# A two-layer graph-attention kernel: adjacency mask turned by DMA, mean subtraction on GpSimd, h1T_hi from PSUM, and a new instruction order

## Chip, core and metric

One core of a Trainium2 chip runs the whole program. The metric is the device time of one execution in microseconds (us). The kernel before takes 394.47 us (median of 3 runs, 393.83 to 396.22).

## What is computed

64 graphs of 128 nodes, 256 features each. Cut to what matters, the reference is:

```python
h = max(layernorm(x), 0)                     # per node, over 256 features
def gat(h, W, a_src, a_dst, bias, concat):   # one attention layer
    xl = (h @ W).reshape(B, N, H, F)
    asrc, adst = einsum(xl, a_src), einsum(xl, a_dst)
    e = leaky_relu(asrc[:, :, None] + adst[:, None], 0.2)
    e = where(adj > 0 or diagonal, e, -1e9)
    p = softmax(e, axis=source)
    return einsum(p, xl) (heads concatenated, or their mean) + bias
h1 = elu(gat(h, W1, ..., concat=True))       # 4 heads of 128
out = x + gat(h1, W2, ..., concat=False)     # 1 head of 256
```

## The kernel before

There is no loop over tiles on the chip. Each of the five engines (PE, ACT, DVE, POOL, SP) has a `body(t)` that is unrolled for t from `FIRST` to `LAST`. A line `b = t + 19` in it says which graph b an instruction treats in step t, so the order of the `if` blocks and their offsets are an order written out by hand: a software pipeline some 20 graphs deep, in which each engine treats every stage once per round, each stage for another graph. Engines are in step by semaphores alone (`wait` before, `then_inc` behind), and most tiles have two buffers (`q = b % 2`). Four graphs make a group g (G = 4): `x`, `adj` and the mask come once per group.

Stages of a graph, with the lines that the prediction speaks of:

- Layernorm: `bn_stats` and `bn_aggr` (L661, L686) on DVE, once per group `rstd` by two small instructions on POOL (L253, L257). DVE subtracts the mean: `hn` (L581).
- PE turns `hn` (`p_hT`, L507). ACT takes `hT_hi` from it (relu, L393), DVE the remainder `hT_lo` (L604). PE multiplies with W1 in high and low parts (L519, L537). DVE scales by rstd and adds the bias: `xl` (L621), 512 features and 4 + 4 attention columns.
- SP writes the 4 source columns of `xl` to `a_scr` in HBM (L173), waits for them and reads them back broadcast over all partitions: `arow` (L168), 512 numbers in the order source, head.
- Mask: DVE makes `neg_mask` for four graphs (bf16, 0 or a large negative number, L701). PE turns it by four transposes into `p_mask` (L451) and ACT copies it to `maskT` (L378).
- POOL adds `arow` and `maskT`: `zpre` (L288), kept in the order source, head. ACT adds the destination column and applies leaky relu head by head: `z` (L340), four instructions that read `zpre` with a step of four numbers, 16 bytes. DVE takes the maximum over sources (`minus_top`, L645), ACT the exponential with its sum (`e`, L324), DVE the reciprocal (L612), POOL the product `prob` (L279).
- PE turns `prob` (L460), ACT copies it (`probT`, L360), PE multiplies with `xl` into `p_o1` (L434). ACT takes the exponential `elu_exp` (L354), DVE makes `h1T` from it and `p_o1` (L651), then `h1T_hi` as a cast of `h1T` (L574). POOL makes `h1T_lo` (L296).
- Layer 2: PE multiplies with W2 (L497, L528), DVE adds the bias (`xl2`, L590), POOL, PE (L550) and ACT (L331) make a row of source terms per group. PE adds mask and row in `p_o2` (L485, L486), ACT `z2` (L371), DVE the maximum (L628), ACT `e2` (L386), PE turns it (L475), DVE copies it (`e2T`, L694), PE makes the output (L467), DVE scales it and adds x (`result`, L677), SP stores it.

Two waits matter below. `hn` on POOL or DVE waits for `p_hT` two graphs earlier, and PE's product into `p_o1` (one buffer) waits until the graph before has been read:

```python
wait(pe, "probT_ready", b + 1)
wait(pe, "h1T_ready", b)
```

Of the kernel before, what the change touches and what calls it, by code (L numbers as in the profile page):

```python
# [5 lines left out]
def preln_gat_residual_kernel(nc: bass.Bass, x, adj, W1, att_src1, att_dst1, b1, W2, att_src2, att_dst2, b2, out):  # L6
# [19 lines left out]
    MS = 4  # L26
# [6 lines left out]
    with ctx:  # L33
# [6 lines left out]
        def sem(name):  # L40
# [82 lines left out]
            "maskT_done", "maskT_ready", "zpre_ready",  # L123
# [22 lines left out]
        def by_source(ap):  # L146
            return ap.rearrange("p (s a) -> p s a", a=H)

        FIRST, LAST = -59, 179
# [4 lines left out]
        def _(sp):  # L154
# [8 lines left out]
            def body(t):  # L163
                b = t - 55
# [5 lines left out]
                b = t - 54  # L170
                if graph(b):
                    wait(sp, "xl_ready", b + 1)
                    sp.dma_start(a_scr[b], xl[:, b % XS, 0, FEAT:XW]).then_inc(S[f"acol_out{b % 4}"], 16)  # L173
                b = t - 71
                if graph(b):
                    wait(sp, "result_ready", b + 1)
                    sp.dma_start(out[b], result[:, b % 4]).then_inc(S[f"stored{b % 4}"], 16)
                if t % G == 0 and group((t - 48) // G):
                    g = (t - 48) // G
                    if g >= 1:  # L180
                        wait(sp, "mask_ready", g - 1)
                        load_adj(g)
                if t % G == 2 and group((t - 38) // G):
                    g = (t - 38) // G
                    if g >= 2:
                        load_x(g)
# [24 lines left out]
        def _(pool):  # L211
# [57 lines left out]
            def body(t):  # L269
                if t == 106:  # L270
                    w1_low()
                if t == 109:
                    w2_products()
                b = t - 113
                if graph(b):
                    q = b % 2
                    wait(pool, "rden_ready", b + 1)
# [3 lines left out]
                b = t - 111  # L281
                if graph(b):
                    g, c = b // G, b % G
                    q = b % 2
                    wait(pool, f"arow_in{b % 4}", 16 * (b // 4 + 1))
                    wait(pool, "maskT_ready", g + 1)
                    wait(pool, "z_ready", b - 1)
                    pool.tensor_tensor(by_source(zpre[:, q]), by_source(arow[:, b % 4]),  # L288
                                       maskT[:, g % MS, c].unsqueeze(2).to_broadcast([128, N, H]), ALU.add)\
                        .then_inc(S["zpre_ready"], 1)  # L290
                b = t - 115
                if graph(b):
# [22 lines left out]
        def _(act):  # L315
            def body(t):
                b = t + 19
# [9 lines left out]
                if t % G == 1 and group((t + 11) // G):  # L327
                    g = (t + 11) // G
                    wait(act, "rows2_done", g + 1)
                    wait(act, "score2_done", G * (g - 1))  # L330
                    act.activation(rows2[:, g % 2], p_rows2, ACT.Copy).then_inc(S["rows2_ready"], 1)  # L331
                b = t + 20
                if graph(b):
                    q = b % 2
                    wait(act, "zpre_ready", b + 1)
                    wait(act, "e_ready", b - 1)
                    wait(act, "top_ready", b - 1)
                    for a in range(4):
                        its = slice(a * 128, (a + 1) * 128)
                        last = act.activation(z[:, q, its], by_source(zpre[:, q])[:, :, a], ACT.Prelu, bias=xl[:, b % XS, 1, FEAT + a:FEAT + a + 1],  # L340
                                              alpha=SLOPE)
                    last.then_inc(S["z_ready"], 1)
                if t == -27:
                    act.wait_ge(S["w1T_done"], 1)
                    act.activation(w1T[:, 0], p_xl[:, 0, :], ACT.Copy).then_inc(S["w1T_ready"], 1)
                if t == -20:
                    act.wait_ge(S["w2_att"], 2)
                    act.activation(w2_hi[:], w2[:], ACT.Copy).then_inc(S["w2_hi_ready"], 1)
                b = t + 17
                if graph(b):  # L350
                    q = b % 2
                    wait(act, "o1_done", b + 1)
                    wait(act, "h1T_ready", b - 1)
                    act.activation(elu_exp[:, q], p_o1[:, :], ACT.Exp, bias=minus_one[:, :]).then_inc(S["eexp_ready"], 1)  # L354
                b = t + 18
                if graph(b):
                    q = b % 2
# [44 lines left out]
        def _(pe):  # L402
# [24 lines left out]
            def body(t):  # L427
# [10 lines left out]
                if t == -59:  # L438
                    w1_turn()
# [299 lines left out]
```

## Time and profile before

| | us |
|---|---|
| median of 3 runs | 394.47 |
| the profiled execution's own time | 393.87 |
| its span, first to last instruction | 392.0 |
| PE busy | 360.4 (92%) |
| ACT busy | 348.2 (89%) |
| DVE busy | 325.6 (83%) |
| POOL busy | 258.3 (66%) |

Busy time counts an instruction from its start to its end. Instructions of PE and ACT overlap their predecessors, so the time that one costs an engine which never waits is the distance from its start to the next start, and not its duration. Between 200 and 240 us PE, ACT and DVE are all busy for over nine tenths; at the end of the span only the last stages are left. The granted TensorE clock is 0.978 of 2.4 GHz over the span.

### The profile page before, as it was taken

How to read it: one execution, taken by the hardware profiler on the slowest of the kernel's cores; microseconds unless marked ns; L12 is line 12 of the kernel's file. 1: busy time of each engine (PE TensorE's matmuls, PEld its weight loads, DVE VectorE, ACT ScalarE, POOL GpSimd, SP SyncE). 2: the span in 40 equal slices, each digit the busy share in tenths (PEclk: the TensorE clock that was granted, in tenths of full speed). 3: DMA queues.
4: the chain of work that ended last, by engine and by line, in shares of the span. 5: the costliest groups of instructions: out<-in, count | busy, mean ns of one | idle time of the engine just before them, and what ended most of it. 6: DMA issues, size and time to landing. Idle time of an engine off the chain costs nothing. (4 is left out here: it accounts for less than half of the span.)

```text
span 392.0 us, 10421 instructions
## 1 busy us (share of the span) xinstructions
PE 360.4 (92%) x2865; PEld 341.0 (87%) x2865; DVE 325.6 (83%) x923; ACT 348.2 (89%) x1188; POOL 258.3 (66%) x308
## 2 busy tenths in 40 slices
PE   4788799999999999999999999999999999977954
PEld 4667799999999999999999999999999999967832
DVE  1867988888999898998989998989999898767732
ACT  2139999999999999999999999999999999999431
POOL 4516778777676868585876767686858678675400
PEclk9999899999999999999999999999999999999975
DMA  6754453534444444535454434453523343330111
GB/s 206 236 132 85 112 132 84 111 81 108 101 107 116 100 124 98 132 97 125 109 133 111 115 101 108 113 98 70 110 74 91 83 82 79 74 80 29 54 54 54
DMA packets 46408, 40.25 MB, mean 103 GB/s; under 512 B 11912, under 2 KB 38160, under 8 KB 46352
## 3 DMA queue, kind: packets, MB, share of 16 engines
q1 hardware_dynamic: 46336, 39.60, 41.7%
q8 instruction: 23, 0.38, 0.4%
q14 instruction: 33, 0.27, 0.4%
q10 hardware_dynamic: 16, 0.00, 0.0%
HBM read 31.07 MB, written 8.52 MB: 101 GB/s over the span
## 5 line engine op out<-in xcount | busy, mean ns | idle before, releaser
L296 POOL TENSOR_TENSOR h1T_lo<-h1T,h1T_hi 128x512 fp32r<-128x512 f32 x64 | 84.3, 1317 | 86.6 <-DVE h1T_hi L574 86.6
L340 ACT ACTIVATE z<-zpre,xl 128x128 f32<-128x128 f32 x256 | 129.3, 761 | 0.0
L324 ACT ACTIVATE e<-z,minus_top 128x128 f32<-128x128 f32 x256 | 115.3, 645 | 1.1 <-DVE minus_top L645 1.0
L324 ACT ACTIVATION_READ_ACCUMULATOR e<-z,minus_top 128x1 f32 x256 | 92.2, 445 | 0.0
L434 PE MATMUL p_o<-probT,xl 128*128 128x128 f32 x512 | 69.4, 279 | 4.7 <-DVE h1T L651 4.7
L288 POOL TENSOR_TENSOR zpre<-arow,maskT 128x512 f32<-128x512 f32 x64 | 69.5, 1086 | 6.4 <-DMA arow<-a_scr 6.4
L645 DVE TENSOR_REDUCE minus_top<-z 128x4 f32<-128x512 f32 x64 | 43.9, 686 | 32.5 <-ACT z L340 31.6
L497 PE MATMUL p_xl<-w_hi,h1T_hi 128*128 128x258 f32 x256 | 69.6, 303 | 0.0
L279 POOL TENSOR_TENSOR prob<-e,rden 128x512 f32<-128x512 f32 x64 | 66.5, 1039 | 4.6 <-DVE rden L612 4.6
L434 PEld LDWEIGHTS p_o<-probT,xl 128*128 128x128 f32 x512 | 63.4, 194 | 5.4 <-ACT probT L360 5.4
L497 PE MATMUL p_xl<-w_lo,h1T_hi 128*128 128x258 f32 x256 | 64.4, 283 | 0.0
L354 ACT ACTIVATE elu_exp<-p_o,minus_one 128x512 f32<-128x512 f32 x64 | 59.0, 922 | 2.4 <-PE p_o L434 2.3
L519 PE MATMUL p_xl<-w_hi,hT_hi 128*128 128x260 f32 x256 | 58.7, 312 | 2.3 <-DVE xl L621 1.2
L360 ACT ACTIVATE probT<-p_turn 128x512 f32<-128x512 f32 x64 | 53.3, 832 | 0.0
L519 PE MATMUL p_xl<-w_lo,hT_hi 128*128 128x260 f32 x256 | 53.2, 290 | 0.0
L393 ACT ACTIVATE hT_hi<-p_hT 128x256 fp32r<-128x256 f32 x64 | 37.1, 579 | 16.8 <-PE p_hT L507 16.8
L621 DVE SCALAR_TENSOR_TENSOR xl<-p_xl,rstd,b_all 128x520 f32<-128x520 f32 x64 | 47.5, 742 | 3.8 <-PE p_xl L537 3.4
L497 PEld LDWEIGHTS p_xl<-w_lo,h1T_hi 128*128 128x128 f32 x256 | 48.5, 189 | 0.0
L497 PEld LDWEIGHTS p_xl<-w_hi,h1T_hi 128*128 128x128 f32 x256 | 48.3, 189 | 0.1
L467 PE MATMUL p_o<-xl,e2T 128*128 128x256 f32 x128 | 41.4, 406 | 7.0 <-DVE e2T L694 6.8
L371 ACT ACTIVATE z<-p_o,xl 128x128 f32<-128x128 f32 x64 | 38.8, 607 | 9.3 <-PE p_o L486 9.3
L651 DVE SCALAR_TENSOR_TENSOR h1T<-elu_exp,p_o 128x512 f32<-128x512 f32 x64 | 43.4, 678 | 1.5 <-ACT elu_exp L354 1.3
(84 smaller groups left out, 861.2 us busy)
## 6 DMA issues: line engine op xcount, KB each, us to landing
arow<-a_scr SPq DMA_DIRECT2D x64, 256.0 KB, 4.1
out_dram<-result SPq DMA_DIRECT2D x64, 128.0 KB, 3.3
xs<-in_x_dram SPq DMA_DIRECT2D x15, 512.0 KB, 5.5
adj_raw<-in_adj_dram SPq DMA_DIRECT2D x16, 256.0 KB, 4.6
a_scr<-xl SPq DMA_DIRECT2D x64, 2.0 KB, 2.8
arow<-in_L_gnn_W_dram SPq DMA_DIRECT2D x2, 256.0 KB, 3.2
w<-in_L_gnn_W_dram SPq DMA_DIRECT2D x1, 512.0 KB, 7.1
xs<-in_x_dram SPq DMA_DIRECT2D x1, 384.0 KB, 5.1
```

What stands on the lines that cost most here:

```text
L279: pool.tensor_tensor(slots(prob[:, q]), slots(e[:, q]), rden[:, q].unsqueeze(2).to_broadcast([128, 4, 128]), ALU.mult)\
L288: pool.tensor_tensor(by_source(zpre[:, q]), by_source(arow[:, b % 4]), maskT[:, g % MS, c].unsqueeze(2).to_broadcast([128, N, H]), ALU.add)\
L296: pool.tensor_tensor(h1T_lo[:, q], h1T[:, q], h1T_hi[:, q].bitcast(fp32), ALU.subtract)\
L324: last = act.activation(e[:, q, its], z[:, q, its], ACT.Exp, bias=minus_top[:, q, a:a + 1], accum_out=den[:, q, a:a + 1])
L340: last = act.activation(z[:, q, its], by_source(zpre[:, q])[:, :, a], ACT.Prelu, bias=xl[:, b % XS, 1, FEAT + a:FEAT + a + 1], alpha=SLOPE)
L354: act.activation(elu_exp[:, q], p_o1[:, :], ACT.Exp, bias=minus_one[:, :]).then_inc(S["eexp_ready"], 1)
L360: act.activation(probT[:, q], p_turn[:, :], ACT.Copy).then_inc(S["probT_ready"], 1)
L434: mm = nc.tensor.matmul(p_o1[:, h * 128:(h + 1) * 128], xl[:, b % XS, h // HALF, (h % HALF) * F:(h % HALF + 1) * F], probT[:, q, h * 128:( ...
L497: nc.tensor.matmul(p_xl2[:, 0:YW], h1T_hi[:, q, h * 128:(h + 1) * 128], w[:, h, :], start=(h == 0 and n == 0), stop=False)
L519: nc.tensor.matmul(p_xl[:, half, 0:XW], hT_hi[:, q, c, :], w[:, c, half, :], start=(c == 0 and n == 0), stop=False)
L621: dve.scalar_tensor_tensor(out=xl[:, b % XS], in0=p_xl[:, :, 0:XW], scalar=rstd[:, g % 3, c:c + 1], in1=b1_all[:], op0=ALU.mult, op1=ALU.a ...
L645: dve.tensor_reduce(minus_top[:, q], slots(z[:, q]), AX.X, ALU.max, negate=True).then_inc(S["top_ready"], 1)
```

## The change

The changed kernel does four things, and has a new order on all engines.

- The mask is turned by a transposing DMA on SP, once per four graphs, from `neg_mask` straight into `maskT`, with 6 buffers in place of 4. PE's four transposes and ACT's copy are gone. `neg_mask` is freed by the DMA.
- `hn` is computed on POOL in place of DVE.
- `h1T_hi` is computed on DVE from `elu_exp` and `p_o1`, by the same operation as `h1T`, in place of a cast of `h1T`. PE's next product into `p_o1` waits for `h1T_hi` instead of `h1T`.
- `zpre` is stored in the order head, source: POOL reads `arow` with a step of four numbers, and ACT reads `zpre` without a step.

```diff
-    MS = 4
+    MS = 6
-        FIRST, LAST = -59, 179
+        FIRST, LAST = -9, 110
...
+                if t % G == 1 and group((t - 29) // G):
+                    g = (t - 29) // G
+                    wait(sp, "mask_ready", g + 1)
+                    wait(sp, "score2_done", G * (g - MS + 1))
+                    wait(sp, "zpre_ready", G * (g - MS + 1))
+                    sp.dma_start(maskT[:, g % MS], neg_mask[:, g % 2].rearrange("p c n -> p (c n)"), transpose=True)\
+                      .then_inc(S[f"maskT_in{g % 2}"], 16)
...
+                    wait(pool, "mv_ready", b + 1)
+                    wait(pool, "hT_done", b - 1)
+                    pool.tensor_scalar(hn[:, q], xs[:, b * D:(b + 1) * D], mean_var[:, g % 3, c, 0:1], None,
+                                       ALU.subtract).then_inc(S["hn_ready"], 1)
...
-                    pool.tensor_tensor(by_source(zpre[:, q]), by_source(arow[:, b % 4]),
-                                       maskT[:, g % MS, c].unsqueeze(2).to_broadcast([128, N, H]), ALU.add)\
+                    pool.tensor_tensor(slots(zpre[:, q]), arow[:, b % 4].rearrange("p (s a) -> p a s", a=4),
+                                       maskT[:, g % MS, c].unsqueeze(1).to_broadcast([128, 4, 128]), ALU.add)\
...
-                        last = act.activation(z[:, q, its], by_source(zpre[:, q])[:, :, a], ACT.Prelu, bias=xl[:, b % XS, 1, FEAT + a:FEAT + a + 1],
+                        last = act.activation(z[:, q, its], zpre[:, q, its], ACT.Prelu, bias=xl[:, b % XS, 1, FEAT + a:FEAT + a + 1],
...
-                    act.activation(maskT[:, g % MS], p_maskT, ACT.Copy)\
-                       .then_inc(S["maskT_ready"], 1)
...
-                    wait(pe, "h1T_ready", b)
+                    wait(pe, "h1T_hi_ready", b)
...
-                        mm = nc.tensor.transpose(p_maskT[:, c, :], neg_mask[:, g % 2, c, :], ident_bf[:, :])
-                    mm.then_inc(S["maskT_done"], 1)
...
-                    dve.tensor_copy(h1T_hi[:, q], h1T[:, q]).then_inc(S["h1T_hi_ready"], 1)
+                    wait(dve, "eexp_ready", b + 1)
+                    wait(dve, "h1T_lo_ready", b - 1)
+                    wait(dve, "xl2_done", b - 1)
+                    dve.scalar_tensor_tensor(out=h1T_hi[:, q], in0=elu_exp[:, q], scalar=1.0, in1=p_o1[:, :],
+                                             op0=ALU.min, op1=ALU.max).then_inc(S["h1T_hi_ready"], 1)
```

The offsets of all other blocks are new too. `result` stood 9 rounds behind `p_o1` (b = t + 8 on DVE, b = t + 17 on PE) and now stands 11 behind it (b = t - 37 and b = t - 26).

What stands in a row on ACT in a round with a mask copy in the middle of the program, before (names as in the program, `e2` and `z2` are those of layer 2):

```order
L340 ACTIVATE z<-zpre,xl 128x128 x4
L354 ACTIVATE elu_exp<-p_o1,minus_one 128x512
L360 ACTIVATE probT<-p_turn 128x512
L371 ACTIVATE z2<-p_o2,xl2 128x128
L378 ACTIVATE maskT<-p_mask 128x512
L386 ACTIVATE e2,den2<-z2,minus_top2 128x128
L393 ACTIVATE hT_hi<-p_hT 128x256
L324 ACTIVATE e,den<-z,minus_top 128x128 x4
L331 ACTIVATE rows2<-p_mask 128x128
```

And a round of ACT now, in the same part of the program:

```order
L340 ACTIVATE z<-zpre,xl 128x128 x4
L358 ACTIVATE e2,den2<-z2,minus_top2 128x128
L366 ACTIVATE elu_exp<-p_o1,minus_one 128x512
L371 ACTIVATE rows2<-p_mask 128x128
L379 ACTIVATE e,den<-z,minus_top 128x128 x4
L387 ACTIVATE hT_hi<-p_hT 128x256
L396 ACTIVATE probT<-p_turn 128x512
L404 ACTIVATE z2<-p_o2,xl2 128x128
```

The copy of the mask is gone, and `e` of a graph now stands two instructions behind `z` of the same graph, where it stood a round behind it.

DVE in a round with `neg_mask` now (`xl<-p_xl,b_all` of 258 columns is `xl2`, the `rden` of 128x1 is that of layer 2):

```order
L567 COPY e2T<-p_o 128x128
L573 SCALAR_TENSOR_TENSOR hT_lo<-p_hT,hT_hi 128x256
L581 TENSOR_REDUCE minus_top<-z 128x4
L587 TENSOR_REDUCE minus_top<-z 128x1
L605 SCALAR_TENSOR_TENSOR neg_mask<-adj_raw,off_diag_neg 128x512
L616 BN_STATS stats<-xs 128x6
L628 RECIPROCAL rden<-den 128x1
L639 TENSOR_TENSOR xl<-p_xl,b_all 128x258
L647 BN_AGGR mean_var<-stats 128x2
L653 SCALAR_TENSOR_TENSOR h1T<-elu_exp,p_o 128x512
L661 SCALAR_TENSOR_TENSOR h1T_hi<-elu_exp,p_o 128x512
L668 RECIPROCAL rden<-den 128x4
```

Between `minus_top` and `h1T_hi` of a round seven instructions stand now, `neg_mask` among them once in four rounds; `hn` is gone from this queue and stands on POOL between `prob` and `zpre`.

SP around a transposing DMA in the middle of the program, now (before, the queue held the same rows without the second, and `arow` ahead of the store to `a_scr` of the next graph):

```order
L164 DMA a_scr<-xl 128x4
L175 DMA_TRANSPOSE maskT<-neg_mask 128x4x128
L184 DMA out_dram<-result 128x256
L189 DMA arow<-a_scr 128x512
L153 DMA xs<-in_x_dram 128x4x256
```

The transposing DMA stands between the store of a graph's columns and their broadcast load, so both it and its wait for `neg_mask` are ahead of one `arow` in four.

## Rows read from the trace of the kernel before

**Rows 1.** Stretches: busy us of PE, PEld, DVE, ACT, POOL; PE clock, DMA share, GB/s.
```profile
200.00:240.00 40.00, 39.48 (x333) 38.14 (x332) 36.93 (x110) 40.00 (x144) 28.09 (x35) 1.00 0.48 118
...
340.00:360.00 20.00, 15.27 (x122) 13.99 (x121) 13.24 (x39) 20.00 (x74) 13.18 (x16) 1.00 0.26 61
```

**Rows 2.** Timeline of ACT, 203 to 227 us: start us, duration us, what.
```profile
204.45 0.85 ACT L360 ACTIVATE probT<-p_turn 128x512 f32<-128x512 f32 x1
...
207.36 2.06 ACT L340 ACTIVATE z<-zpre,xl 128x128 f32<-128x128 f32 x4
209.04 0.95 ACT L354 ACTIVATE elu_exp<-p_o,minus_one 128x512 f32<-128x512 f32 x1
209.61 0.86 ACT L360 ACTIVATE probT<-p_turn 128x512 f32<-128x512 f32 x1
...
225.74 0.91 ACT L360 ACTIVATE probT<-p_turn 128x512 f32<-128x512 f32 x1
```

**Rows 3.** Timeline of PE, 200 to 212 us; in brackets the idle time ahead.
```profile
199.75 0.64 PE L528 MATMUL p_xl<-w_hi,h1T_lo 128*128 128x258 f32 x4
...
204.90 0.65 PE L528 MATMUL p_xl<-w_hi,h1T_lo 128*128 128x258 f32 x4
...
207.20 0.40 PE L451 MATMUL p_mask<-ident_bf,neg_mask 128*128 128x128 bf16 x4 [0.28 <-DVE neg_mask L701]
...
210.73 0.65 PE L528 MATMUL p_xl<-w_hi,h1T_lo 128*128 128x258 f32 x4
```

**Rows 4.** ACT's instructions on tile z: duration ns least/median/most, first and last start.
```profile
L340 ACT ACTIVATE z<-zpre,xl x256: 503/734/1045, 26.3 to 356.2; 128x128 f32<-128x128 f32 x128
L324 ACT ACTIVATE e<-z,minus_top x256: 385/622/919, 30.5 to 359.4; 128x128 f32<-128x128 f32 x128
...
L371 ACT ACTIVATE z<-p_o,xl x64: 367/596/871, 72.4 to 382.1; 128x128 f32<-128x128 f32 x64
```

**Rows 5.** Groups of POOL: busy us, mean ns of one, idle us ahead.
```profile
L288 POOL TENSOR_TENSOR zpre<-arow,maskT 128x512 f32<-128x512 f32 x64 | 69.5, 1086 | 6.4 <-DMA arow<-a_scr 6.4
...
L279 POOL TENSOR_TENSOR prob<-e,rden 128x512 f32<-128x512 f32 x64 | 66.5, 1039 | 4.6 <-DVE rden L612 4.6
...
L235 POOL TENSOR_TENSOR w_lo<-arow,w_hi 128x1024 fp32r<-128x1024 f32 x1 | 2.4, 2350 | 2.4 <-ACT w_hi L363 2.4
...
L226 POOL TENSOR_SCALAR off_diag_neg<-ident 128x128 f32<-128x128 f32 x1 | 0.3, 348 | 0.1
```

**Rows 6.** Timeline of DVE, 200 to 212 us.
```profile
204.88 0.68 DVE L651 SCALAR_TENSOR_TENSOR h1T<-elu_exp,p_o 128x512 f32<-128x512 f32 x1
205.47 0.42 DVE L661 BATCH_NORM_STATS2 stats<-xs 128x6 f32<-128x256 f32 x1
...
207.06 0.42 DVE L574 CAST h1T_hi<-h1T 128x512 fp32r<-128x512 f32 x1
207.39 0.35 DVE L581 TENSOR_SCALAR hn<-xs,mean_var 128x256 f32<-128x256 f32 x1
207.66 0.42 DVE L590 TENSOR_TENSOR xl<-p_xl,b_all 128x258 f32<-128x258 f32 x1
```

**Rows 7.** neg_mask: durations ns (least/median/most); timeline near 39 us, DVE, then POOL.
```profile
L701 DVE SCALAR_TENSOR_TENSOR neg_mask<-adj_raw,off_diag_neg x16: 658/680/2498, 11.3 to 313.2; 128x512 bf16<-128x512 int32 x16
...
39.06 2.50 DVE L701 SCALAR_TENSOR_TENSOR neg_mask<-adj_raw,off_diag_neg 128x512 bf16<-128x512 int32 x1
...
38.64 2.38 POOL L247 TENSOR_TENSOR w_lo<-w,w_hi 128x1032 fp32r<-128x1032 f32 x1
```

**Rows 8.** DMA issues: count, KB each, median us from issue to landing.
```profile
arow<-a_scr SPq DMA_DIRECT2D x64, 256.0 KB, 4.1
...
a_scr<-xl SPq DMA_DIRECT2D x64, 2.0 KB, 2.8
```

**Rows 9.** Timeline of the late part, ACT and then DVE.
```profile
340.08 2.28 ACT L340 ACTIVATE z<-zpre,xl 128x128 f32<-128x128 f32 x4
...
354.94 2.26 ACT L340 ACTIVATE z<-zpre,xl 128x128 f32<-128x128 f32 x4
...
374.83 0.48 DVE L677 SCALAR_TENSOR_TENSOR result<-p_o,rden,xs 128x256 f32<-128x256 f32 x1 [1.26 <-ACT z L371]
...
377.02 0.48 DVE L677 SCALAR_TENSOR_TENSOR result<-p_o,rden,xs 128x256 f32<-128x256 f32 x1 [1.26 <-ACT z L371]
```

More of the change, by code:

```diff
@@ L169, in body @@
                       .then_inc(S[f"arow_in{b % 4}"], 16)
[L170 to L186, printed above, removed]
             for c in range(KC):
@@ L271, in body @@
+                if t % G == 2 and group((t - 38) // G):
+                    g = (t - 38) // G
+                    wait(pool, "xl2_ready", G * (g + 1))
+                    wait(pool, "rows2_done", g - 1)
+                    split(xl2[:, g % 3, :, DO], cols2_res[:, :], [cols2_part[:, g % 2, NP * p:NP * p + 4] for p in range(3)],
+                          3 * g, "cols2_step", "cols2_ready")
+                if t == 23:
                     w1_low()
-                if t == 109:
-                    w2_products()
@@ L277, in body @@
+                if t % G == 1 and group((t - 25) // G):
+                    g = (t - 25) // G
+                    layernorm_scale(g)
+                if t == 28:
+                    w2_products()
+                b = t - 30
+                if graph(b):
+                    q = b % 2
+                    if b == 0:
+                        pool.wait_ge(S["w2_att"], 2)
                     wait(pool, "rden_ready", b + 1)
@@ L326, in body @@
                     last.then_inc(S["e_ready"], 1)
[L327 to L332, printed above, removed]
+                b = t - 20
                 if graph(b):
                     q = b % 2
[L335 to L339, printed above, removed]
-                        last = act.activation(z[:, q, its], by_source(zpre[:, q])[:, :, a], ACT.Prelu, bias=xl[:, b % XS, 1, FEAT + a:FEAT + a + 1],
[L341 to L349, printed above, removed]
+                    wait(act, "hT_done", b + 1)
+                    wait(act, "xl_done", b - 1)
+                    act.activation(hT_hi[:, q], p_hT[:, 0:D].rearrange("p (n m) -> p n m", n=KC), ACT.Relu)\
+                       .then_inc(S["hT_hi_ready"], 1)
+                b = t - 26
                 if graph(b):
                     q = b % 2
[L352 to L357, printed above, removed]
+                    if b == 0:
+                        act.wait_ge(S["w2_att"], 2)
                     wait(act, "turn_done", b + 1)
@@ L427, in body @@
             def body(t):
-                b = t + 17
-                if graph(b):
-                    q = b % 2
-                    wait(pe, "probT_ready", b + 1)
-                    wait(pe, "h1T_ready", b)
-                    for h in range(H):
-                        mm = nc.tensor.matmul(p_o1[:, h * 128:(h + 1) * 128],
-                                              xl[:, b % XS, h // HALF, (h % HALF) * F:(h % HALF + 1) * F],
-                                              probT[:, q, h * 128:(h + 1) * 128], start=True, stop=True)
-                    mm.then_inc(S["o1_done"], 1)
@@ L488, in body @@
-                b = t + 16
-                if graph(b):
-                    q = b % 2
-                    if b == 0:
-                        pe.wait_ge(S["w2_lo_ready"], 1)
-                    wait(pe, "h1T_hi_ready", b + 1)
-                    wait(pe, "xl2_ready", b)
-                    for h in range(H):
-                        for n, w in enumerate((w2_hi, w2_lo)):
-                            nc.tensor.matmul(p_xl2[:, 0:YW], h1T_hi[:, q, h * 128:(h + 1) * 128], w[:, h, :],
-                                             start=(h == 0 and n == 0), stop=False)
```

479 lines of the change are left out of this document (249 added, 230 removed).

## The prediction

> **What bounds the kernel now.** I read the busy table by stretch first, then the timelines of ACT and PE in the middle, then the end. In the middle stretch ACT is busy 40.00 of 40 us, PE 39.48, DVE 36.93, POOL 28.09 [rows 1]. The timeline of ACT shows the period: four rounds, one group, run from the `probT` at 204.45 to that at 225.74, 21.29 us; a plain round is 5.16 (204.45 to 209.61) and one in four is longer by 21.29 - 4 x 5.16 = 0.65 us [rows 2]. That round holds the mask copy and `rows2`.
>
> PE runs at the same pace for a reason of its own. Its plain round is 204.90 - 199.75 = 5.15 us, with no idle time shown in it; the round with the mask is 210.73 - 204.90 = 5.83 [rows 3], 0.68 more, made of four short transposes and a wait for `neg_mask`. So two engines are full at once: what is taken from ACT alone gains nothing, and the change has to pay on both. It does: the mask copy and the transposes leave in the same round. PE's plain round of 5.15 is then the floor.
>
> Where ACT alone is full is the late part: between 340 and 360 us PE is busy 15.27 of 20 us and ACT 20.00 [rows 1], three rounds of ACT from one `z` to another take 354.94 - 340.08 = 14.86 us, 4.95 each [rows 9].
>
> **The change part by part.**
>
> *Mask by DMA.* Gone per group: ACT's copy, PE's four transposes and PE's wait. On PE that is 0.68 us. One small transpose per group (for `rows2`) stays; I give it 0.1 us. PE's group is then 4 x 5.15 + 0.1 = 20.7.
>
> *`z` without the step.* The least duration of one `z` is 503 ns, of one `e` (same size, from SBUF) 385, of one `z2` (leaky relu too, from PSUM) 367 [rows 4]. The three differ in what they read, and only `z` reads with a step, so leaky relu is not what is slow. I take 503 - 385 = 118 ns off each: 4 x 0.118 = 0.47 us of ACT per round. Four `z` take 209.04 - 207.36 = 1.68 us now [rows 2] and would take 1.21. ACT's round falls from 5.16 to 4.69, with `rows2` to some 4.75. Bounds: 0 to 0.54 (4 x 136 ns, to `z2`). ACT then has 0.4 us to spare per round, and this edit pays only where ACT alone was full.
>
> *`zpre` with the step.* POOL's read of `arow` now has the 16-byte step. No row shows POOL reading so. Nearest rows: 1.09 us now, and 2.35 for twice the elements [rows 5]; the lower bound is `prob`, 1.04. I take the price ACT pays per element, 118/128 = 0.92 ns, times 512 = 0.47 us: 1.55 us per `zpre`, between the ends and nearer the lower.
>
> The Trainium skill, GPSIMD Engine Reference, section "Performance pitfalls for Q7 kernels", speaks against this edit: reads of SBUF with a step over 8 bytes cost about 2.9 cycles per element where they would cost 1.9. By that, an estimate from the page, 512 x 1.0/1.2 GHz = 0.43 us would be added, and the sum would stay where it is; no run here shows it yet.
>
> *`hn` on POOL.* DVE loses 207.66 - 207.39 = 0.27 us per round [rows 6]. POOL gains an operation on 256 elements per partition: between 0.35 us (128 elements, one input) and 1.04 (512, two inputs) [rows 5]; I take 0.47, a little above the lower end as the row of its own kind. POOL's work per graph is now 28.09/(40/5.32) = 3.74 us [rows 1], since a graph takes 21.29/4 = 5.32; it becomes 3.74 + 0.47 + 0.47 = 4.68, bounds 4.04 to 6.04. Below 5.15, it stays covered, by PE's matmuls.
>
> *`h1T_hi` from PSUM.* The cast cost 207.39 - 207.06 = 0.33 us; the operation that makes `h1T` costs 205.47 - 204.88 = 0.59 [rows 6], so DVE gains 0.26, and with `hn` gone DVE's round is unchanged (-0.01). What gets tighter is a wait: PE's next product into `p_o1` waits for `h1T_hi`, 0.59 us behind `h1T`. Behind that product on PE stand all matmuls of the next round.
>
> *Waits of DVE on POOL.* At 39.06 `neg_mask` took 2.50 us where the median is 0.68: it ended only after POOL's `w2_lo` (38.64 + 2.38 = 41.02) [rows 7]. Beside a fuller POOL `neg_mask` will wait for the rest of one POOL instruction, 0 to 1.55 us, once per group.
>
> *DMA.* SP gets 16 transposing DMAs, each ahead of one `arow` in four. From the end of `xl` of a graph to its `minus_top` are some 3.3 rounds by the order now, 16.8 us; `zpre` 1.55 and `z` 1.3 have to fit, which leaves 13.9 us. The store to `a_scr` needs 2.8 us and the load of `arow` 4.1 [rows 8]; for the group's first graph SP waits for `neg_mask`, some 3.4 us behind `xl`, and issues three DMAs, 1.1 us. 3.4 + 1.1 + 4.1 = 8.6, so 5.3 us are left for the transposing DMA itself. The trace shows none; I take its cost as hidden (bounds: 0 and its excess over 5.3 us, per group). The page VectorE: DVE Perf Modes of the Trainium skill, section "The three transpose paths", has 1.31 us for a 128x128 block this way; four would be 5.2 us if they went one by one, an estimate that just fits, and no row here shows one.
>
> *Rounds at the end.* `result` stands 11 rounds behind `p_o1`, 9 before. At the end a round lasts from one `result` to the next, 377.02 - 374.83 = 2.19 us [rows 9]; two more are +4.4.
>
> *Start.* POOL waits 6.4 us for the first `arow` [rows 5]; part of that can be won, since `hn` no longer shares DVE's queue with the first `xl`. Against it, the products of W2 now stand ahead of the first `zpre` on POOL. I choose -2 us, bounds -5 and +3; for the fill up to some 90 us, where mask rounds stand too, another -1.5.
>
> **Sum.** Middle: some 245 us, 11.5 groups, from 21.29 to 20.75 (20.7 and 0.05 for waits): -6.2. Late part: five rounds, 0.47 each: -2.3. End +4.4, start -2, fill -1.5. Together -7.6: 393.87 - 7.6 = 386.3 us for the profiled execution, whose span is 392.0. The median of the runs is 0.6 above that execution, so the forecast is 387.0 (386.9 rounded).
>
> **Rivals.**
>
> *POOL becomes the bound (slower).* If the step doubles `zpre` to 2.35 us, POOL's graph is 3.74 + 1.26 + 0.47 = 5.47, above PE's 5.15 and above the 5.32 of now. It decides from `zpre` + `hn` = 2.5 us on, and costs more than before from 2.67. Price: 0.15 x 60 graphs = 9, the end 4.4, nothing won in start, fill and late part: 394.5 + 13.4 = 408. For it: no row of POOL with a step. Against it: ACT's price for the same step makes 1.55. Chance 0.13.
>
> *A late mask.* If a transposing DMA holds the queue 2 us beyond its 5.3, 15 groups pay 30 us: 417 with the rest of the sum. The first `zpre` of each group would wait for a DMA. Against it: POOL's wait for `arow` is 6.4 us in all, over 64 of them [rows 5]. Chance 0.05.
>
> *The gain is eaten by the new waits.* In a group's mask round DVE goes from `minus_top` through `neg_mask` (0.6 and up to 1.55 of waiting for POOL) to `h1T_hi`, for which PE now waits. If that loses PE 0.5 us per group, the period stays 21.25, the fill gains nothing, and start, late part and end cancel: 394. For it: rows 7. Against it: ACT has 0.4 us per round to run ahead with `z`, and DVE's round is not longer. Chance 0.22.
>
> *`z` gains nothing without the step*, so ACT stays at 5.16 a round: the group is 20.85, the late part gives nothing: 390. Chance 0.05.
>
> **How the numbers follow.** The forecast has 0.55; its own range is 380 (PE's round without any wait, start -5) to 391. Faster by over 1%, below 390.5, which is about what a measurement here can tell: 0.52 from the forecast, half of the last rival, 0.01 of the rest, about 0.56. Within 1%, 390.5 to 398.4: the eaten gain 0.22, 0.03 each of forecast and last rival, 0.27. Slower: POOL and DMA, 0.17. The range has to take in the eaten gain and the milder half of the POOL case: 379 to 401.
>
> **What would show it.** Right: four rounds of ACT take 20.7 to 20.9 us, ACT shows idle time while PE shows none, `z` is near 385 ns at least, `zpre` near 1.5 us, no wait for `maskT`, and `result` at the end has two more rounds. Wrong: POOL without idle time in the middle, PE waiting for `h1T_hi`, `hn` or `xl` in every group, or POOL and PE waiting for the transposing DMA.

## The result, and the profile after

The changed kernel takes 390.77 us (median of 4 runs, 390.33 to 391.26) against 394.36 us before (4 runs): a ratio of 0.9917, 95% interval 0.9889 to 0.9945. It is faster by 3.6 us, under 1%, where 7.5 us were forecast. The profiled execution took 390.88 us, its span is 389.1 us.

The busy table by stretch, columns as in [rows 1]:

```profile
200.00:240.00 40.00, 39.84 (x335) 38.73 (x334) 35.97 (x100) 37.21 (x140) 39.38 (x43) 1.00 0.52 124
340.00:360.00 20.00, 18.44 (x141) 16.30 (x140) 14.35 (x42) 17.75 (x67) 14.99 (x16) 1.00 0.22 61
```

ACT, full before, is busy 37.21 of 40 us. POOL has gone from 28.09 to 39.38. The groups on the page show who waits (busy us, mean ns of one, idle us ahead):

```profile
L340 ACT ACTIVATE z<-zpre,xl 128x128 f32<-128x128 f32 x256 | 81.8, 395 | 18.0 <-POOL zpre L289 17.8
L289 POOL TENSOR_TENSOR zpre<-arow,maskT 128x512 f32<-128x512 f32 x64 | 91.7, 1433 | 0.0
...
L322 POOL TENSOR_TENSOR prob<-e,rden 128x512 f32<-128x512 f32 x64 | 73.5, 1149 | 4.7 <-DVE rden L668 4.7
...
L280 POOL TENSOR_SCALAR hn<-xs,mean_var 128x256 f32<-128x256 f32 x64 | 60.0, 937 | 5.6 <-PE p_hT L462 3.1
```

`z` waits 17.8 us for `zpre`, and `zpre` never waits: POOL's queue always has work ready for it. Here are the rows of POOL over one group, and beside the long `prob` what DVE does:

```profile
206.87 1.04 POOL L322 TENSOR_TENSOR prob<-e,rden 128x512 f32<-128x512 f32 x1
207.89 0.92 POOL L280 TENSOR_SCALAR hn<-xs,mean_var 128x256 f32<-128x256 f32 x1
208.78 1.43 POOL L289 TENSOR_TENSOR zpre<-arow,maskT 128x512 f32<-128x512 f32 x1
210.16 1.31 POOL L308 TENSOR_TENSOR h1T_lo<-h1T,h1T_hi 128x512 fp32r<-128x512 f32 x1
211.43 0.26 POOL L257 TENSOR_SCALAR var_eps<-mean_var 128x4 f32<-128x4 f32 x1
...
212.78 1.04 POOL L322 TENSOR_TENSOR prob<-e,rden 128x512 f32<-128x512 f32 x1
...
216.07 0.19 POOL L265 CAST cols_part<-xl 128x4 bf16<-128x4 f32 x1
...
217.03 1.30 POOL L308 TENSOR_TENSOR h1T_lo<-h1T,h1T_hi 128x512 fp32r<-128x512 f32 x1
218.27 1.57 POOL L322 TENSOR_TENSOR prob<-e,rden 128x512 f32<-128x512 f32 x1
...
227.86 1.04 POOL L322 TENSOR_TENSOR prob<-e,rden 128x512 f32<-128x512 f32 x1
...
218.26 0.68 DVE L605 SCALAR_TENSOR_TENSOR neg_mask<-adj_raw,off_diag_neg 128x512 bf16<-128x512 int32 x1
```

From the `prob` at 206.87 to that at 227.86, four rounds later, POOL has no pause: 20.99 us. A round without the extra work of a group is, by the distance of starts, 1.02 (`prob`) + 0.89 (`hn`) + 1.38 (`zpre`) + 1.27 (`h1T_lo`), some 4.55; four make 18.2. Once per group come 1.35 for `rstd` (211.43 to 212.78), 0.96 for `cols_part`, the split of a column in high and low parts (216.07 to 217.03), and 0.54 by which the `prob` at 218.27 lasts longer while `neg_mask` runs on DVE.

The end has its two more rounds, [rows 9]:

```profile
384.22 0.48 DVE L691 SCALAR_TENSOR_TENSOR result<-p_o,rden,xs 128x256 f32<-128x256 f32 x1 [1.52 <-PE p_o L487]
384.62 0.28 DVE L567 COPY e2T<-p_o 128x128 f32<-128x128 f32 x1
386.37 0.48 DVE L691 SCALAR_TENSOR_TENSOR result<-p_o,rden,xs 128x256 f32<-128x256 f32 x1 [1.47 <-PE p_o L487]
```

### The profile page after: what moved, and what is told of

It reads as the page before. It is cut to its first block, busy times and chain, and to the rows that moved or that the text cites. A ratio compares the mean times of both kernels' runs of the same rounds, so it can differ in the third digit from the quotient of the medians.

```text
span 389.1 us, 10343 instructions
## 1 busy us (share of the span) xinstructions
PE 355.3 (91%) x2801; PEld 333.3 (86%) x2801; DVE 313.5 (81%) x859; ACT 317.9 (82%) x1172; POOL 341.9 (88%) x372
## 4 chain that ended last, share of the span: by engine, by line
POOL 35%; PE 32%; issue 15%; ACT 10%; DVE 4%; DMA 2%; POOLq 1%; SPq 1%; DVEq 0%; ACTq 0%
POOL prob L322 12%; POOL zpre L289 9%; POOL hn L280 8%; PE p_xl L528 6%; PE p_xl L454 6%; PE p_o L538 5%; ACT z L340 5%; PE p_o L487 3%; PE p_xl L516 3%; POOL h1T_lo L308 3%; PE p_turn L496 3%; PE p_xl L469 3%; ACT e L379 2%; DMA b_all<-in_L_gnn_b_dram 2%; PE p_hT L462 1%
## 5 line engine op out<-in xcount | busy, mean ns | idle before, releaser
L379 ACT ACTIVATE e<-z,minus_top 128x128 f32<-128x128 f32 x256 | 99.4, 395 | 1.7 <-DVE minus_top L581 1.5
L340 ACT ACTIVATE z<-zpre,xl 128x128 f32<-128x128 f32 x256 | 81.8, 395 | 18.0 <-POOL zpre L289 17.8
L289 POOL TENSOR_TENSOR zpre<-arow,maskT 128x512 f32<-128x512 f32 x64 | 91.7, 1433 | 0.0
L280 POOL TENSOR_SCALAR hn<-xs,mean_var 128x256 f32<-128x256 f32 x64 | 60.0, 937 | 5.6 <-PE p_hT L462 3.1
L379 ACT ACTIVATION_READ_ACCUMULATOR e<-z,minus_top 128x1 f32 x256 | 49.9, 195 | 0.0
L516 PE MATMUL p_xl<-w_hi,hT_lo 128*128 128x260 f32 x256 | 46.8, 305 | 0.0
L469 PE MATMUL p_xl<-w_hi,h1T_lo 128*128 128x258 f32 x256 | 46.3, 303 | 0.0
L366 ACT ACTIVATE elu_exp<-p_o,minus_one 128x512 f32<-128x512 f32 x64 | 43.5, 679 | 2.6 <-PE p_o L538 1.4
L691 DVE SCALAR_TENSOR_TENSOR result<-p_o,rden,xs 128x256 f32<-128x256 f32 x64 | 30.6, 478 | 18.4 <-ACT z L404 14.1
L454 PEld LDWEIGHTS p_xl<-w_hi,hT_hi 128*128 128x128 f32 x256 | 39.8, 192 | 6.4 <-ACT hT_hi L387 4.0
```

Source lines behind the costliest of these rows:

```text
L280: pool.tensor_scalar(hn[:, q], xs[:, b * D:(b + 1) * D], mean_var[:, g % 3, c, 0:1], None, ALU.subtract).then_inc(S["hn_ready"], 1)
L289: pool.tensor_tensor(slots(zpre[:, q]), arow[:, b % 4].rearrange("p (s a) -> p a s", a=4), maskT[:, g % MS, c].unsqueeze(1).to_broadcast([ ...
L340: last = act.activation(z[:, q, its], zpre[:, q, its], ACT.Prelu, bias=xl[:, b % XS, 1, FEAT + a:FEAT + a + 1], alpha=SLOPE)
L379: last = act.activation(e[:, q, its], z[:, q, its], ACT.Exp, bias=minus_top[:, q, a:a + 1], accum_out=den[:, q, a:a + 1])
L454: nc.tensor.matmul(p_xl[:, half, 0:XW], hT_hi[:, q, c, :], w[:, c, half, :], start=(c == 0 and n == 0), stop=False)
L469: mm = nc.tensor.matmul(p_xl2[:, 0:YW], h1T_lo[:, q, h * 128:(h + 1) * 128], w2_hi[:, h, :], start=False, stop=(h == H - 1))
```

## The experiments

The theory: POOL has become the bound, by the price of `hn` and by `prob`'s meeting with `neg_mask`. Its rivals: the new waits among DVE, PE and ACT; the transposing DMA; TensorE's own round. Each run is marked by the starts of `probT` of graphs 0, 8, 56 and 63 in its profiled execution, read to 0.1 us; "per four" is the stretch from 8 to 56 divided by 12 groups. The ratio is to the runs of the kernel before that were made beside it.

| kernel | median us | ratio (95%) | first `probT` | 0 to 8 | 8 to 56 (per four) | 56 to 63 | 63 to end |
|---|---|---|---|---|---|---|---|
| before | 394.4 | | 37.8 | 38.9 | 255.6 (21.30) | 31.7 | 28.0 |
| changed | 390.8 | 0.992 (0.989 to 0.995) | 34.3 | 39.0 | 252.4 (21.03) | 31.3 | 32.1 |
| mask2 | 391.9 | 0.994 (0.991 to 0.997) | 34.6 | 39.8 | 252.1 (21.01) | 31.3 | 31.4 |
| hn_dve | 393.2 | 0.997 (0.994 to 1.000) | 35.7 | 37.8 | 252.9 (21.07) | 31.7 | 31.7 |
| hn_tt | 385.5 | 0.977 (0.974 to 0.981) | 34.1 | 36.7 | 249.9 (20.83) | 31.4 | 31.4 |
| hn_imm | 398.0 | one run | 35.0 | 40.0 | 258.5 (21.54) | 31.3 | 31.4 |
| after_psum | 384.6 | 0.975 (0.971 to 0.979) | 35.9 | 37.8 | 248.0 (20.66) | 31.4 | 30.2 |
| tt_psum | 381.4 | 0.968 (0.963 to 0.972) | 36.1 | 36.4 | 246.9 (20.58) | 31.3 | 31.2 |
| dve_psum | 385.3 | 0.975 (0.969 to 0.980) | 36.5 | 37.3 | 247.2 (20.60) | 31.4 | 31.7 |
| z_head | 394.0 | 0.999 (0.997 to 1.002) | 34.4 | 38.8 | 253.0 (21.08) | 33.2 | 31.6 |
| b_z | 384.9 | 0.975 (0.972 to 0.979) | 37.0 | 38.6 | 249.2 (20.76) | 29.7 | 28.2 |
| b_mask | 388.1 | 0.983 (0.980 to 0.987) | 36.5 | 39.4 | 250.3 (20.85) | 31.3 | 28.4 |
| b_z_mask | 382.4 | 0.970 (0.967 to 0.973) | 36.4 | 39.6 | 246.8 (20.57) | 29.3 | 27.9 |
| b_all | 389.2 | 0.989 (0.984 to 0.994) | 35.1 | 43.0 | 250.7 (20.89) | 29.4 | 28.9 |
| b_full | 382.8 | 0.973 (0.968 to 0.978) | 35.2 | 39.9 | 246.7 (20.55) | 30.2 | 28.2 |
| b_best | 382.3 | 0.970 (0.966 to 0.974) | 34.7 | 41.1 | 246.7 (20.56) | 29.7 | 27.6 |

**mask2: the transposing DMA twice.**

```diff
                     sp.dma_start(maskT[:, g % MS], neg_mask[:, g % 2].rearrange("p c n -> p (c n)"), transpose=True)\
                       .then_inc(S[f"maskT_in{g % 2}"], 16)
+                    sp.dma_start(maskT2[:, g % 2], neg_mask[:, g % 2].rearrange("p c n -> p (c n)"), transpose=True)\
+                      .then_inc(S[f"maskT_in{g % 2}"], 16)
```

> The transposing DMA is issued twice per group, the second into a spare tile, and whoever waits for the mask waits for both. Theory (that DMA is hidden): group and time as in the changed kernel within 0.3 us per group, 390 to 393. Rival (the DMA or SP's queue lies on the path, through the arow behind it): each group pays the second transfer, 1.2 us of issue to 2.7 us, 14 to 40 us in all.

The middle is 252.1 us against 252.4, and the time, 1.1 us more, is in the theory's range. The DMA is hidden, even doubled.

**hn_dve: the mean subtraction back on DVE.**

```diff
-                    pool.tensor_scalar(hn[:, q], xs[:, b * D:(b + 1) * D], mean_var[:, g % 3, c, 0:1], None,
...
+                    dve.tensor_scalar(hn[:, q], xs[:, b * D:(b + 1) * D], mean_var[:, g % 3, c, 0:1], None,
```

> The mean subtraction hn goes back from GpSimd to VectorE (between the reciprocal rden and xl), all else as in the changed kernel. Theory (POOL is the bound of the middle, and hn at 0.92 us per graph is what makes it so): POOL falls from 5.26 to 4.33 us per graph and shows idle time; PE's own round is the next floor, so a group of four rounds falls from 21.03 to between 20.6 and 20.8 us, and over some 13 groups the time falls by 3.5 to 5.5 us against 390.8. Rival (the new waits among VectorE, PE and ACT set the period, through h1T_hi for which the next product into p_o1 waits): VectorE has 0.27 us more per round ahead of its h1T, the group stays at 21.0 or grows to 22.1, the time is 391 to 404. Rival (the transposing DMA): no change, 391.

Neither side had it right: POOL is idle again, yet the period stays. The numbers are the first rival's (21.07 and 393.2 us), but its cause is not seen: PE waits for `h1T_hi` 0.2 us in the whole run. Four of the 11 groups between 90 and 320 us have no long round and take 20.7 us; in the other seven one round takes 6.2 us. The tile view of `neg_mask` (least, median, most ns):

```profile
L597 DVE SCALAR_TENSOR_TENSOR neg_mask<-adj_raw,off_diag_neg x16: 677/1558/1782, 17.3 to 324.4; 128x512 bf16<-128x512 int32 x16
```

One of the long ones in the timeline, DVE first, then POOL:

```profile
197.37 1.76 DVE L597 SCALAR_TENSOR_TENSOR neg_mask<-adj_raw,off_diag_neg 128x512 bf16<-128x512 int32 x1
...
197.30 1.28 POOL L300 TENSOR_TENSOR h1T_lo<-h1T,h1T_hi 128x512 fp32r<-128x512 f32 x1
201.27 1.06 POOL L314 TENSOR_TENSOR prob<-e,rden 128x512 f32<-128x512 f32 x1 [2.70 <-DVE rden L660]
```

`neg_mask` starts 0.07 us behind `h1T_lo` and ends 0.55 us after it: it waits until `h1T_lo` is through, and everything behind it on DVE, `rden` for `prob` too, comes late. The runs scatter from 390.4 to 396.1.

**hn_tt and hn_imm: the form of `hn` on POOL.** hn_tt subtracts two tensors:

```diff
-                    pool.tensor_scalar(hn[:, q], xs[:, b * D:(b + 1) * D], mean_var[:, g % 3, c, 0:1], None,
-                                       ALU.subtract).then_inc(S["hn_ready"], 1)
+                    pool.tensor_tensor(hn[:, q], xs[:, b * D:(b + 1) * D],
+                                       mean_var[:, g % 3, c, 0:1].to_broadcast([128, D]), ALU.subtract).then_inc(S["hn_ready"], 1)
```

> hn stays on GpSimd, but as the subtraction of two tensors, the mean broadcast along the row, in place of a subtraction of a scalar per partition. Theory (the scalar per partition is what makes hn dear): hn falls from 0.93 to some 0.55 us, half of what prob takes for twice the elements; POOL's graph falls from 5.26 to 4.89 us, the group from 21.03 to 20.7, the time by 3 to 5 us. Rival (256 elements cost 0.9 us on GpSimd in any form): hn stays near 0.9, group and time unchanged.

hn_imm leaves the mean subtraction out:

```diff
-                    pool.tensor_scalar(hn[:, q], xs[:, b * D:(b + 1) * D], mean_var[:, g % 3, c, 0:1], None,
-                                       ALU.subtract).then_inc(S["hn_ready"], 1)
+                    pool.tensor_scalar(hn[:, q], xs[:, b * D:(b + 1) * D], 0.0, 0.0,
+                                       ALU.subtract, ALU.add).then_inc(S["hn_ready"], 1)
```

> hn on GpSimd with constants in place of the mean (0 is subtracted and 0 added: the mean subtraction is left out). A price by itself: if the scalar per partition is dear, hn falls from 0.93 to 0.45 to 0.55 us (0.348 us for 128 elements of the same form is the nearest row) and the group falls to 20.7; if it is the size, hn stays near 0.9.

The rows of `hn`, of the changed kernel, hn_tt and hn_imm:

```profile
L280 POOL TENSOR_SCALAR hn<-xs,mean_var x64: 916/928/1373, 10.8 to 324.9; 128x256 f32<-128x256 f32 x64
```
```profile
L280 POOL TENSOR_TENSOR hn<-xs,mean_var x64: 602/615/1066, 10.3 to 317.7; 128x256 f32<-128x256 f32 x64
```
```profile
L280 POOL TENSOR_SCALAR hn<-xs x64: 1059/1072/1527, 11.3 to 332.7; 128x256 f32<-128x256 f32 x64
```

The form with scalars is dear with a scalar per partition and without: two operations with constants cost more still, which neither side of hn_imm had. What the scalar per partition costs by itself stays open, as hn_imm has a second operation too. As a subtraction of two tensors `hn` takes 0.615 us. The middle follows: 4 x 0.144 = 0.58 us more work per group make 0.51 more period (hn_imm). On the way down the other cost comes back. In hn_tt POOL is busy 36.5 of 40 us, but now `neg_mask` is the one that waits, in 9 of 11 groups, and `h1T_lo` behind it waits for `neg_mask` (the tile view, then one of them in the timeline, DVE first, then POOL):

```profile
L605 DVE SCALAR_TENSOR_TENSOR neg_mask<-adj_raw,off_diag_neg x16: 679/1719/1757, 16.7 to 318.5; 128x512 bf16<-128x512 int32 x16
```
```profile
213.44 1.75 DVE L605 SCALAR_TENSOR_TENSOR neg_mask<-adj_raw,off_diag_neg 128x512 bf16<-128x512 int32 x1
...
213.20 1.44 POOL L289 TENSOR_TENSOR zpre<-arow,maskT 128x512 f32<-128x512 f32 x1
214.58 1.75 POOL L308 TENSOR_TENSOR h1T_lo<-h1T,h1T_hi 128x512 fp32r<-128x512 f32 x1
```

**tt_psum, dve_psum, after_psum: `neg_mask` with one input from PSUM.** The mask's constant is copied once to a free part of PSUM. `neg_mask` also moves two instructions later on DVE, and PE and DVE wait for one another where they share that bank; these were not tried by themselves, but the trace below settles the move.

```diff
-                                             in1=off_diag_neg[:, :].unsqueeze(1).to_broadcast([128, G, N]),
+                                             in1=p_off[:, :].unsqueeze(1).to_broadcast([128, G, N]),
```

> hn as the subtraction of two tensors on GpSimd, and neg_mask reads off_diag_neg from PSUM (copied there once) in place of SBUF; it stands two instructions later on VectorE. Theory (neg_mask and a GpSimd instruction that meet wait for one another because both of its inputs come from SBUF): neg_mask takes 0.7 us in all groups where it took 1.7 us in 9 of 11, no GpSimd instruction is stretched beside it, the group falls from 20.9 to 20.7, the time by 1 to 3.5 us below that of the kernel with hn alone changed (385.5). Rival (it is the 32-bit integers it reads or the bf16 it writes): durations, group and time stay as with hn alone changed.

> hn on VectorE and neg_mask with one input from PSUM. Theory (the rounds of 6.2 us, one in 7 of 11 groups with hn on VectorE, are neg_mask's wait for a GpSimd instruction, and not the longer round of VectorE): no such rounds are left, every group takes 20.7 us, and the time falls below the changed kernel's 390.8 by 3 to 5 us. Rival (VectorE's own round is too long with hn in it): rounds over 5.5 us remain and the time is 389 or more.

> The changed kernel with hn on GpSimd as it is (0.93 us), and only neg_mask's second input read from PSUM. Theory (GpSimd's own work is 20.5 us per group, just below TensorE's 20.68, and what makes it the bound is the 0.54 us that prob is held up beside neg_mask): no prob is stretched, the group falls from 21.03 to between 20.68 and 20.8, the time by 3 to 5 us, to 386 to 388. Rival (the price of hn alone makes GpSimd the bound): the group stays at 20.95 or more, the time at 389.5 or more.

All three went the theory's way and somewhat beyond its numbers (tt_psum 4.1 us below hn_tt, dve_psum 5.5 and after_psum 6.2 below the changed kernel). The rows of after_psum, which has this edit alone: the stretch, then the tiles `neg_mask` and `prob`.

```profile
200.00:240.00 40.00, 40.00 (x337) 39.07 (x336) 36.13 (x104) 38.12 (x142) 39.38 (x44) 1.00 0.53 124
```
```profile
L634 DVE SCALAR_TENSOR_TENSOR neg_mask<-adj_raw,p_mask x16: 670/689/690, 18.7 to 319.9; 128x512 bf16<-128x512 int32 x16
...
L323 POOL TENSOR_TENSOR prob<-e,rden x64: 1029/1040/1071, 32.1 to 350.1; 128x512 f32<-128x512 f32 x64
```

POOL is as busy as in the changed kernel, 39.38 of 40 us, and in each of the 12 groups from 90 us on `neg_mask` still overlaps an instruction of POOL; yet it takes 0.67 to 0.69 us and no `prob` is longer than 1.07. So it is not the later place on DVE that ends the waiting. PE reaches 40.00 and its own period, 20.7. With `hn` at its full price, then, POOL's 20.5 us per group (20.99 less 0.54) just fit below PE's 20.7; the 0.54 us lifted it above. The Trainium skill states this rule (SBUF — State Buffer, section "Who interferes with whom"): a VectorE instruction with two inputs in SBUF contends with a GpSimd instruction that reads SBUF, and the one that issues second waits until the first is through. The traces agree in both directions: 1.76 us in place of 0.68 for `neg_mask`, 1.57 in place of 1.04 for `prob`.

**z_head and b_z: the order of `zpre` undone, and alone.** z_head is the changed kernel with `zpre` in source-head order; b_z is the kernel before with `zpre` in head order (this diff; z_head is its reverse):

```diff
-                    pool.tensor_tensor(by_source(zpre[:, q]), by_source(arow[:, b % 4]),
-                                       maskT[:, g % MS, c].unsqueeze(2).to_broadcast([128, N, H]), ALU.add)\
+                    pool.tensor_tensor(slots(zpre[:, q]), arow[:, b % 4].rearrange("p (s a) -> p a s", a=4),
+                                       maskT[:, g % MS, c].unsqueeze(1).to_broadcast([128, 4, 128]), ALU.add)\
...
-                        last = act.activation(z[:, q, its], by_source(zpre[:, q])[:, :, a], ACT.Prelu,
+                        last = act.activation(z[:, q, its], zpre[:, q, its], ACT.Prelu,
```

> The changed kernel with zpre in source-head order again: GpSimd reads and writes without a step, ScalarE reads zpre with the step for z. Theory (GpSimd is the bound by some 0.3 us per group, and ScalarE's relief is worth nothing in the middle): GpSimd's zpre falls from 1.43 to 1.08 us, its graph from 5.26 to 4.9; z rises from 0.395 to 0.5 us each; ScalarE's group without the mask copy is 21.29 - 0.65 + 0.27 for rows2 = 20.9, so a group takes 20.8 to 21.0 where it took 21.03, the late part loses 1 to 2 us, and the time is 389 to 392. Rival (ScalarE's relief carries the gain): the group goes to 21.3 or more, the time to 394 or more.

> The kernel before with zpre in head order alone: ScalarE reads z without a step, GpSimd reads arow with one. Theory (ScalarE and TensorE were full at once, each with its own long mask round): z falls to 0.39 us each, ScalarE shows idle time, the group stays between 21.15 and 21.3, only the late part gains 1 to 2 us; the time is 391.5 to 394. Rival (ScalarE alone was the bound): the group falls by 1 us or more, the time to 382 or less.

z_head keeps the changed kernel's middle (253.0 against 252.4) and loses 1.9 us late, as the theory had it; its median is 2 us above that range and at the edge of the rival's (its runs go from 392.6 to 396.3). With the step ACT is full, 39.87 of 40 us, at 21.1 per group (b_mask below, with the same work on ACT in the old order, takes 20.85; why it is 0.2 more here is not shown):

```profile
200.00:240.00 40.00, 39.86 (x332) 38.64 (x330) 36.81 (x102) 39.87 (x137) 36.55 (x44) 1.00 0.52 127
```

b_z is the largest miss: its time lies between my two cases, nearer the rival. This one edit gains 9.5 us, 2.6 times what the whole change gains. The stretch in b_z, and PE's timeline at the mask's transposes:

```profile
200.00:240.00 40.00, 40.00 (x342) 39.08 (x341) 37.57 (x112) 37.94 (x145) 31.88 (x36) 1.00 0.44 114
```
```profile
203.41 0.39 PE L451 MATMUL p_mask<-ident_bf,neg_mask 128*128 128x128 bf16 x4
203.63 0.61 PE L460 MATMUL p_turn<-ident,prob 128*128 128x128 f32 x4
```

Free of ACT, PE's mask round costs 0.22 us more (203.41 to 203.63), not 0.68. Its group in the steady middle (`probT` 16 to 48) is 20.93 us, 21.30 before. So ACT alone was the bound before; PE could go 0.37 us per group faster. PE's 20.93 is about four plain rounds of 5.15, the 0.22 and 0.1 for `rows2`: in the plain rounds both engines were full, and what ACT held up was the mask round.

That is 3.7 of the 6.4 us that b_z gains between graphs 8 and 56. The other 2.7 come from graphs 8 to 16. The stretch of the first four of these rounds, in the kernel before and in b_z:

```profile
76.65:97.94 21.29, 21.02 (x178) 20.20 (x177) 18.57 (x54) 21.29 (x75) 15.29 (x19) 1.00 0.42 98
```
```profile
75.63:94.95 19.32, 19.32 (x167) 18.91 (x167) 19.03 (x54) 19.32 (x75) 16.95 (x19) 1.00 0.37 87
```

Before, PE was busy 21.02 of 21.29 us there, and yet these rounds go 2.0 us faster once ACT is relieved. So PE's busy share did not show that it had time to spare.

**b_mask and b_z_mask: the mask by DMA in the old order**, alone and with the edit of b_z.

```diff
-                    act.activation(maskT[:, g % MS], p_maskT, ACT.Copy)\
-                       .then_inc(S["maskT_ready"], 1)
...
-                        mm = nc.tensor.transpose(p_maskT[:, c, :], neg_mask[:, g % 2, c, :], ident_bf[:, :])
-                    mm.then_inc(S["maskT_done"], 1)
...
+                    sp.dma_start(maskT[:, g % MS], neg_mask[:, g % 2].rearrange("p c n -> p (c n)"), transpose=True)\
+                      .then_inc(S[f"maskT_in{g % 2}"], 16)
```

> The kernel before with the mask turned by DMA alone; ScalarE still reads zpre with the step. Theory (ScalarE alone was the bound, and the copy of the mask costs it no more than the 21.30 - 21.08 us by which the changed kernel with zpre in source-head order lies below the kernel before): the group is 21.0 to 21.1, the time 390.5 to 392.5. Rival (the prediction's account: the mask round is 0.65 us longer on both engines because of the mask): the group falls to 20.65 to 20.8, the time to 385 to 388.

> The kernel before, in its own order, with two edits of the four: zpre in head order, and the mask turned by DMA. TensorE and ScalarE lose the mask's transposes and copy. Theory (with ScalarE relieved TensorE is the bound, and the mask costs it 0.22 us per group, not 0.68): the group falls from the 20.93 of the kernel with zpre alone changed to 20.7, rounds at the end stay as few as before (28 us behind the last probT), and the time is 381 to 383. Rival (the mask costs TensorE 0.68): group 20.3 or less. Rival (the transposing DMA delays arow in this order): groups of 21 us or more, time over 385.

The mask by DMA alone gains 6 us: the group falls by 0.45, more than my theory's 0.22 and nearer the rival's 0.65; ACT stays full, 40.00 of 40 us between 200 and 240. PE shows 40.00 there too, at 20.85 per group where its own period is 20.7. On top of b_z it brings 2.4 us, 0.2 per group, which is PE's 0.22; what I expected of b_z_mask came.

**b_all, b_full, b_best: the order of the work.** b_all has the four edits in the order of before; b_full adds the two mended costs (`hn` as in hn_tt, `neg_mask` as in tt_psum); b_best is b_full with `h1T_hi` cast from `h1T` as before.

> All four edits in the order of the kernel before (hn on GpSimd between zpre and h1T_lo). Theory (the edits carry the middle, GpSimd's meeting with neg_mask costs it what it costs the changed kernel, the order costs the end): a group of 20.7 to 21.05, some 28 us behind the last probT instead of 32.1, the time 3 to 6 us below the changed kernel's 390.8, so 385 to 388. Rival (the new order is what makes the four edits work, in this one hn is late for TensorE): groups of 21.3 or more, time over 390.

> As all four edits in the old order, with hn as the subtraction of two tensors and neg_mask's second input from PSUM. Theory: nothing is stretched, TensorE's 20.68 is the group, 28 us behind the last probT; the time is 377.5 to 381, below all kernels so far. Rival (start and fill of the old order cost what the end saves): 381 to 383.

> As the last, but h1T_hi stays the cast from h1T. Theory (h1T_hi from PSUM earns nothing by itself, since VectorE is not the bound): group 20.6 to 20.7, time within 1.5 us of the last. Rival (the cast, a copy within SBUF, meets GpSimd as hn does on VectorE): the cast takes 0.9 us and more in some rounds and the time is over 2 us above the last.

Their edits, beside those shown above, are that `hn` stands on POOL between `zpre` and `h1T_lo` and, but for b_best, that `h1T_hi` comes from PSUM:

```diff
-                    dve.tensor_copy(h1T_hi[:, q], h1T[:, q]).then_inc(S["h1T_hi_ready"], 1)
...
+                    dve.scalar_tensor_tensor(out=h1T_hi[:, q], in0=elu_exp[:, q], scalar=1.0, in1=p_o1[:, :],
+                                             op0=ALU.min, op1=ALU.max).then_inc(S["h1T_hi_ready"], 1)
```

b_all is close to the changed kernel, at the upper edge of what was allowed and beyond it by 1 us: what its end saves (3.2 us) and its late part (1.9), its fill largely gives back (43.0 against 39.0). b_full shows its rival: its middle is as short as any, but fill and end together (39.9 + 28.2 = 68.1) are no shorter than tt_psum's (36.4 + 31.2 = 67.6). b_best is its equal in time, though its cast, a copy within SBUF, is stretched too:

```profile
L570 DVE CAST h1T_hi<-h1T x64: 408/662/1358, 42.0 to 357.0; 128x512 fp32r<-128x512 f32 x64
```

tt_psum, b_z_mask, b_best and b_full lie within 381.4 to 382.8 us, with intervals that overlap. All four stand at PE's period and beat both the kernel before and the changed one; which of them is best is not settled.

## Why the prediction was right and wrong

- **The step that failed** is "Below 5.15, it stays covered, by PE's matmuls", on POOL's sum of 4.68 us per graph. It measured 5.25. `hn` was the mis-sized term: 0.92 us where I took 0.47 from a row of 128 elements [rows 5]; that row's 2.7 ns per element alone make 0.70 for 256, and hn_imm, which has the form of that row (two operations with constants), takes 1.06. `zpre`'s step cost +0.35 where I had +0.47. The rule of the Trainium skill (GPSIMD Engine Reference, section "Performance pitfalls for Q7 kernels") made it +0.43, an estimate; the trace agrees in sign and is a fifth smaller. And one term was missing: 0.54 us per group of `prob` held up by `neg_mask`. With these, 3.74 + 0.92 + 0.35 + 0.14 make 5.15; the last 0.1 or so is that I counted POOL by its busy time, which leaves out the gaps behind short instructions (0.62 of 40 us). after_psum shows that the held-up `prob` decides: without it the middle is 248.0 us, 1.4 below what I forecast (255.6 - 6.2 = 249.4).
- **"Waits of DVE on POOL"** was the right mechanism with half its parties. I read [rows 7] as DVE waiting for POOL. It goes both ways, and in the changed kernel POOL paid. As a rival it had 0.5 us per group in PE's wait for `h1T_hi`; the trace shows no such wait, but a loss of 0.37 us per group (21.03 against 20.66) for this cause. Nor was it `neg_mask` alone that waited: in the kernel before, 14 of the 64 casts to `h1T_hi` took 0.70 to 1.25 us instead of 0.42, each begun while POOL was running.
- **The bound of before** was misread: "two engines are full at once: what is taken from ACT alone gains nothing". b_z refutes it. PE's 0.68 us in the mask round were 0.22 of its own and for the rest ACT's pace showing in PE, and between graphs 8 and 16, which the prediction does not treat apart, ACT alone held up plain rounds too (5.17 us, 4.66 in b_z). For the plain rounds of the steady middle the reading was right: PE's floor of 5.15 makes 20.6 for four, where the best versions stand.
- **Middle**: forecast -6.2, measured -3.2, for the reasons above.
- **Fill**: forecast -1.5, measured +0.1. It too is POOL's: with the cheaper `hn` it is 36.7, -2.2.
- **Late part**: forecast -2.3, measured -0.4. The four rounds from 57 to 61 do fall by 0.35 to 0.5 us each, but the round before them is still a long one of POOL (+0.4), and the last but one now has layer 2 of two more rounds behind it (4.39 us, 3.24 before). That is the order: in the table's kernels with the new order this round takes 4.39 us or more, in those with the old order 3.40 or less.
- **Right**: `z` without the step (384 ns at least, 503 before: -0.12 each), the DMA hidden, the end (+4.1 for +4.4), and the sign of the start (-3.5 for -2).

## What to carry to other kernels

Ask of every VectorE instruction beside a busy GpSimd where its inputs lie: with two in SBUF it and GpSimd took turns, and a constant moved to PSUM ended that here for 6 us. Price an operation on GpSimd by a row of the same form and the same size: 256 elements cost 0.6 us with two tensors and 0.9 with a scalar, and for one form 128 cost 0.35 and 256 cost 1.06. And a second engine that is busy 99% may only be keeping the pace of the first, for all or part of each round: try the cheap relief of the first by itself before building on both.

## What the runs showed of the hardware

- GpSimd: a subtraction of a scalar on 128x256 takes 0.916 us at least, two operations with constants 1.059 (0.348 on 128x128, [rows 5]), a subtraction of a broadcast tensor 0.602.
- VectorE copies and scalar operations with one input, SBUF to SBUF, can wait for GpSimd too: the cast above, up to 1.36 us for 0.41 (the 9 of 64 that met no GpSimd instruction took 0.41 or 0.42), and `hn` on DVE in b_z_mask:

```profile
L567 DVE TENSOR_SCALAR hn<-xs,mean_var x64: 321/342/1942, 11.9 to 320.2; 128x256 f32<-128x256 f32 x64
```

- A transposing DMA of 128x512 bf16 within SBUF lands after 2.7 us (median of 16), issued by SP, whose queue it holds 1.19 us. The prediction's estimate of 5.2 us, four times the 1.31 us that the Trainium skill (VectorE: DVE Perf Modes, "The three transpose paths") has for one block, was too high.

```profile
L175 SPq DMA_TRANSPOSE maskT<-neg_mask x16: 1189/1193/2219, 18.2 to 324.1; - x16
```
